# Order of VectorE's and ScalarE's work in the attention slots of a two-layer decoder

### Which function is being tuned?

```
x = x + L0_attn(layernorm(x))          # sign weights with scales, 8 kv heads
x = x + L0_xattn(layernorm(x), ctx)    # 32 heads of 128, q and k RMS-normed
x = x + L0_ffn(layernorm(x))           # block-argmax sparse ffn, 1792 rows
x = x + L1_attn(layernorm(x))          # one kv head, alibi, causal
x = x + L1_xattn(layernorm(x), ctx, ctx, mask)   # 8 kv heads
x = x + L1_ffn(layernorm(x))           # 8 experts, top 2, LoRA
```

### What was edited?

`taken_early` is gone. It let VectorE, ahead of `invert(s - 1)`, take the y item and, where the slot's first part held nothing else and the next slot had a y, the two rows x0 and x1 of the slot's own second part. In its place `soon` leaves ahead of `invert(s - 1)` only y1, in slots whose second part has x3 of the group after next; y0 is taken in its ordinary position, and x0 and x1 at the start of the next slot. The two steps that make the mask's bias move from slot NP + 3 (11) to slot NP (8) of the second build. ScalarE computes the layer norm's root (`scalar_sd`) after it has kept the items of the slot's second part, not before.

```diff
--- before.py
+++ after.py
@@ -423,18 +423,6 @@
 
             return plan[s][part] + ([(0, "o_scale")] if sign and s == 2 and part == 0 else [])
 
-        def taken_early(s, part):
-
-            if s >= SLOTS - 1 or s >= LASTP:
-                return []
-            rows = [item for item in filled(s, 1) if item[1][0] == "x"]
-            ys = [item for item in filled(s, 0) if item[1][0] == "y"] if len(rows) == 2 else []
-            if part == 0:
-                return ys
-            free = all(item in ys for item in filled(s, 0))
-            follows = any(item[1][0] == "y" for item in filled(s + 1, 0))
-            return rows if free and follows and len(rows) == len(filled(s, 1)) and rows[0][1] == "x0" else []
-
         def stats_slots(i):
             late = {NG + 1: {NP * 7 + 2: (0, 1), NP * 7 + 3: (2, 3)}, NG + 2: {NP * 7 + 7: (0, 1), NP * 8: (2, 3)},
                     NG + 3: {NP * 8 + 3: (0, 1), NP * 8 + 4: (2,), NP * 8 + 5: (3,)}}
@@ -645,15 +633,15 @@
                 for item in filled(s, 0):
                     if item[1] == "k":
                         keep(item)
-                for i in range(2, NX):
-                    if s == sd_slot(i):
-                        ln.scalar_sd(eng, i)
                 for item in filled(s, 1):
                     keep(item)
                 if sign and s in EARLY:
                     n = EARLY[s]
                     eng.wait_ge(e_landed.sem, e_landed.at(0, 32 if n < 2 * KC else 48))
                     eng.activation(early_of[n][0], early_of[n][2], ACT.Copy).then_inc(e_hi.sem, 1)
+                for i in range(2, NX):
+                    if s == sd_slot(i):
+                        ln.scalar_sd(eng, i)
                 if pair and 1 <= s <= KC:
                     weight_hi(0, f"o{s - 1}")
                 for g, name in weight_slots(s):
@@ -873,8 +861,7 @@
             for s in range(SLOTS):
                 if s > 0:
                     for item in filled(s - 1, 1):
-                        if item not in taken_early(s - 1, 1):
-                            take(item)
+                        take(item)
                 if s < LASTP:
                     if sign:
                         max_pair(s)
@@ -890,18 +877,17 @@
                 for item in weight_slots(s - 1):
                     if item in BY_VECTOR:
                         weight_lo(item)
-                for item in taken_early(s, 0):
-                    take(item)
-                for item in taken_early(s, 1):
+                soon = [(i, name) for i, name in filled(s, 0) if name == "y1" and (i + 2, "x3") in filled(s, 1)]
+                for item in soon:
                     take(item)
                 if 1 <= s < LASTP + 1:
                     invert(s - 1)
                 if LAG + 2 <= s < LASTP + LAG + 2 and s % 2 == 1:
                     low_o((s - LAG - 2) // 2)
                 for item in filled(s, 0):
-                    if item not in taken_early(s, 0):
+                    if item not in soon:
                         take(item)
-                if pair and s == NP + 3:
+                if pair and s == NP:
                     step(eng.tensor_copy(mbias[:, :], mraw[:, :]))
                     step(eng.tensor_scalar(mbias[:, :], mbias[:, :], 1.0, float(np.finfo(np.float32).max),
                                            ALU.subtract, ALU.mult))
```

### What does the profiler show before the change?

The page is one execution under the profiler, slowest core; times in us unless marked ns, Lnnn a source line. Parts: engine busy times, 40 slices in busy tenths (PEclk is TensorE's granted clock), DMA queues, the critical chain, the costliest instruction groups (busy, mean ns, idle before and its releaser), DMA issues. The chain is left out here.

```text
span 2260.1 us, 39463 instructions
## 1 busy us (share of the span) xinstructions
PE 2193.7 (97%) x15918; PEld 1735.2 (77%) x15918; DVE 1368.4 (61%) x2383; ACT 1016.3 (45%) x1734; POOL 886.8 (39%) x659
## 2 busy tenths in 40 slices
PE   7997999999999999999999999999999999999998
PEld 4775878778787787877878777888887777777776
DVE  7887533343333453433333458797785888888866
ACT  6774543445435454344543452111102656666532
POOL 2675231432414413143231345121122768777711
PEclk9999999999999999999999999999999999999999
DMA  4000111110112101011010113000002000100001
GB/s 165 2 20 21 57 38 38 38 57 19 38 38 75 57 20 38 38 38 56 20 38 36 38 54 110 0 0 0 0 1 75 20 1 16 49 26 11 2 1 75
DMA packets 23032, 80.65 MB, mean 36 GB/s; under 512 B 4048, under 2 KB 6224, under 8 KB 16720
## 3 DMA queue, kind: packets, MB, share of 16 engines
q1 hardware_dynamic: 22864, 78.28, 10.1%
HBM read 74.08 MB, written 4.19 MB: 35 GB/s over the span
## 5 line engine op out<-in xcount | busy, mean ns | idle before, releaser
L2566 PE MATMUL xat_TP<-shared_rounded 128*128 128x512 f32 x1024 | 322.6, 396 | 5.8 <-issue 5.8
L2240 POOL TENSOR_TENSOR xat_T<-xat_T,xat_mask 128x512 f32<-128x512 f32 x64 | 81.5, 1296 | 523.5 <-DVE xat_T L2330 523.5
L104 PE MATMUL xat_G<-xat_xnT_hi,shared_rounded 128*128 128x512 f32 x768 | 249.1, 397 | 0.0
L2227 POOL TENSOR_TENSOR shared_rounded<-shared_landing,shared_rounded 128x2048 fp32r<-128x2048 f32 x39 | 179.5, 4612 | 153.2 <-ACT shared_rounded L2084 153.2
L2566 PEld LDWEIGHTS xat_TP<-shared_rounded 128*128 128x128 f32 x1024 | 187.2, 188 | 58.0 <-issue 22.4
L2357 DVE TENSOR_TENSOR X<-X,xat_TP 128x512 f32<-128x512 f32 x128 | 87.0, 680 | 198.4 <-PE xat_TP L2566 198.3
L2321 DVE RECIPROCAL xat_q_inv_rms<-xat_OT 128x16 f32<-128x16 f32 x32 | 8.3, 258 | 322.5 <-PE xat_OT L2493 322.5
L2566 PE MATMUL xat_TP<-shared_rounded,xat_oT_lo 128*128 128x512 f32 x512 | 199.8, 390 | 0.0
L104 PE MATMUL ffn_H<-shared_rounded 128*128 128x448 f32 (+1 forms) x816 | 180.1, 369 | 3.3 <-DVE ffn_h_kept L1394 2.0
L1326 POOL TENSOR_TENSOR ffn_one_hot<-ffn_one_hot,ffn_block_rank 128x448 f32<-128x448 f32 x64 | 75.3, 1177 | 254.5 <-DVE ffn_one_hot L1375 254.5
L684 POOL TENSOR_TENSOR two_T<-two_T,two_row_max 128x512 f32<-128x512 f32 x128 | 131.6, 1050 | 102.5 <-DVE two_row_max L775 102.2
(11 more groups left out here) (362 smaller groups left out, 5024.3 us busy)
## 6 DMA issues: line engine op xcount, KB each, us to landing
shared_landing<-in_Cq_q SPq DMA_DIRECT2D x16, 1024.0 KB, 4.9
shared_landing<-in_Cq_o SPq DMA_DIRECT2D x16, 1024.0 KB, 4.9
shared_landing<-in_Cq_kv SPq DMA_DIRECT2D x8, 1024.0 KB, 6.9
shared_landing<-in_ctxT_paired SPq DMA_DIRECT2D x4, 1024.0 KB, 6.8
two_ctxT_raw<-in_ctxT SPq DMA_DIRECT2D x8, 512.0 KB, 3.7
shared_landing<-in_w1T SPq DMA_DIRECT2D x8, 448.0 KB, 3.9
shared_landing<-in_w SPq DMA_DIRECT2D x7, 512.0 KB, 3.5
out<-X SPq DMA_DIRECT2D x6, 512.0 KB, 3.0
```

Source lines behind the costliest of these rows:

```text
L104: last = eng.matmul(out, a, b, start=(n == 0), stop=(n == len(steps) - 1))
L2227: return eng.tensor_tensor(w[1][:, :, :], landed[:, :, :], w[0][:, :, :].bitcast(F32), ALU.subtract)
L2240: eng.tensor_tensor(T[:, n, :, :], T[:, n, :, :], mask[:, :].unsqueeze(1).to_broadcast([P, ROWS, SEQ]), ALU.add)\
L2566: last = eng.matmul(TP[m % 2][:, :], x, w, start=(n == 0), stop=(n == len(steps) - 1))
```

### How long did it take before?

| | |
|---|---|
| median of 3 runs | 2263.11 us (2261.86 to 2264.95) |
| the profiled execution | 2261.86 us, span 2260.1 us |
| TensorE (PE) busy | 2193.7 us, 97% |
| VectorE (DVE) busy | 1368.4 us, 61% |
| ScalarE (ACT) busy | 1016.3 us, 45% |
| GpSimd (POOL) busy | 886.8 us, 39% |

### What happened to the run time?

The kernel now needs 0.55% more time.

| | before | after |
|---|---|---|
| median of 5 runs | 2264.95 us (2261.86 to 2265.89) | 2278.05 us (2275.35 to 2282.08) |
| ratio | | 1.0055, 95% interval 1.0043 to 1.0067 |
| span of the profiled execution | 2260.1 us | 2277.7 us |

What follows compares the result with a forecast made beforehand. TensorE was taken to bound the kernel where the change acts. The terms 1.5 (x0 and x1), 0.5 (first attention and y0) and 1.2 us (mask bias) gave 3.2 us slower: 2266 us, range 2261 to 2271.

Steps and rivals of the forecast that it cites:

- ScalarE's root: Layer norm's root, computed later on ScalarE: said to have a slot of room, with no time added to the sum.
- The takes of x0 and x1: Later attentions: y1 slips about 0.45 us behind VectorE's later low halves; 0.3 us in each of five slots, 1.5 us.
- The forecast's way to the other side: Nine slots' earlier reciprocals (1.2 us each) and y0 no longer holding VectorE shorten waits: about 2257 us; faster 0.08.
- The late y0: One slot with an early y0, now taken later: 0.5 us together with the two slots of the first attention.
- The mask bias: Two steps moved ahead of x0 and x1 in the first such slot: about 1.2 us, delaying y1 there fully.

### Why the forecast had the direction and missed the size

The forecast was 2266 us, 3.2 us slower, with a range of 2261 to 2271; measured were 2278 us, 12.5 us slower by the ratio. A slot below is one step of an attention, with the scores of half the heads of one tile.

**The main cause is ScalarE's root, which the forecast priced at nothing.** The prediction said that the later root "has a slot of room". That is true of its reader, VectorE, which in the changed kernel starts on it 4.4 us after it is done (1846.34 against 1841.93), and wrong of ScalarE's own list. With only the root moved, the kernel took 2270.8 us and was 0.31% slower (0.22 to 0.40), 7 us of the 12.5; the changed kernel with only the root put back was 0.18% slower than before instead of 0.55%. The step missed is that the root brings a table load with it, and that both then stand in front of ScalarE's next copy. In the rows below, two_PT is a copy of transposed probabilities (PT), which the product with the values and TensorE's next transposition (two_TP) wait for, and two_qT is the copy of the query product q1. ScalarE before, with the transposition that comes behind these copies:

```profile
1828.91 0.60 ACT L570 ACTIVATE two_PT<-two_TP 128x512 f32<-128x512 f32 x1 [2.76 <-PE two_TP L1034]
1829.52 1.28 ACT L205 ACT_TABLE_LOAD   x1
1830.82 0.30 ACT L205 ACTIVATE two_ln_small<-two_ln_small,headmask_eps 128x4 f32<-128x4 f32 x1
...
1831.66 0.60 ACT L547 ACTIVATE two_qT<-two_G 128x512 f32<-128x512 f32 x1 [0.54 <-PE two_G L104]
1832.15 0.59 ACT L570 ACTIVATE two_PT<-two_TP 128x512 f32<-128x512 f32 x1
1832.76 1.28 ACT L564 ACT_TABLE_LOAD   x1
1834.05 1.15 ACT L564 ACTIVATE two_T<-two_T 128x512 f32<-128x512 f32 x2
...
1836.32 0.60 ACT L570 ACTIVATE two_PT<-two_TP 128x512 f32<-128x512 f32 x1
1837.91 0.60 PE L1034 MATMUL two_TP<-ident,two_T 128*128 128x128 f32 x4
```

And in the changed kernel, the same slots:

```profile
1839.73 0.60 ACT L535 ACTIVATE two_qT<-two_G 128x512 f32<-128x512 f32 x1 [2.15 <-PE two_G L104]
1840.34 1.28 ACT L205 ACT_TABLE_LOAD   x1
1841.63 0.30 ACT L205 ACTIVATE two_ln_small<-two_ln_small,headmask_eps 128x4 f32<-128x4 f32 x1
1841.84 0.58 ACT L558 ACTIVATE two_PT<-two_TP 128x512 f32<-128x512 f32 x1
1842.43 1.28 ACT L552 ACT_TABLE_LOAD   x1
...
1843.73 1.16 ACT L552 ACTIVATE two_T<-two_T 128x512 f32<-128x512 f32 x2
...
1845.99 0.60 ACT L558 ACTIVATE two_PT<-two_TP 128x512 f32<-128x512 f32 x1
1846.49 0.59 ACT L535 ACTIVATE two_qT<-two_G 128x512 f32<-128x512 f32 x1
1846.73 0.63 PE L1020 MATMUL two_TP<-ident,two_T 128*128 128x128 f32 x4 [0.59 <-ACT two_PT L558]
```

Before, load and root filled the time in which ScalarE waited for TensorE's q1 product; 0.54 us of the wait remained. After, ScalarE waits 2.15 us idle and then runs the load and the root with the next PT copy queued behind. From the q1 copy to the second PT copy behind it takes 4.66 us before (1831.66 to 1836.32) and 6.26 us after (1839.73 to 1845.99): 1.6 us, the load and the root. Some of it is slack, and 0.8 us comes out at TensorE, which waits for that copy. Nine slots have such a delay, of 0.8 to 1.6 us each. That the load is what costs, and neither the root's late result nor its own 0.3 us, is shown by the kernel that loads the table early with an extra root of an unused value and still computes the real one late: it took the time of before (2264.65 us, ratio 0.9997, 0.9987 to 1.0006). The number of loads never changed, nine in front of roots and nine in front of exponentials from 1734 to 2198 us of the trace before, and as many in the others: only what they displaced did.

The Trainium skill, page ScalarE: Activation LUTs, section Table sets: the hidden batching unit, puts exp and sqrt in different sets and the cheap functions in every set. The trace agrees: a load stands before the root and another before the next exponential, and none before the copies between them. The section What ACT_TABLE_LOAD costs gives 1283 ns for the load, the number of every load here, and about 1380 ns more for a drain; no such drain shows in these rows, where the load begins 0.01 us after the copy before it ends and the root 0.02 us after the load. The measurement decides: the switch costs 1.30 us here (1829.52 to 1830.82).

**The takes of x0 and x1 were priced rightly.** The forecast was that the output product y1 slips 0.45 us behind VectorE's later low halves of x0 and x1, and that 0.25 to 0.3 us of it comes through, as an existing wait of x3 swallows the rest. From the scores' start to y1 it was 1.60 us before (1850.21 to 1851.81) and 2.05 us after (1859.08 to 1861.13), 0.45 us more. With VectorE's takes alone moved, the kernel took 3.2 us longer; its slots behind x0 and x1 lose 0.22 to 0.28 us each, 1.5 us in six, where the forecast had 0.3 us in five. In the first attention they lose nothing: in the trace of that kernel y1 starts 0.47 us later there, and TensorE's existing wait for the y1 addition falls from 1.06 to 0.57 us. The forecast's way to the other side, that the earlier reciprocals shorten waits, did not show: in that trace no slot gains more than 0.04 us.

**The late y0 was mis-sized.** The forecast gave it and the first attention 0.5 us together. But in that slot TensorE already waited for VectorE. Before, the addition of the output product y0 (X<-X) came 1.2 us after the maxima began, and TensorE waited 0.91 us for it; after, the row sum and the reciprocal stand between, the addition comes at 2.6 us, and TensorE waits 2.12 us. First before, then after:

```profile
2006.27 1.26 DVE L775 TENSOR_REDUCE two_row_max<-two_T 128x8 f32<-128x512 f32 x2
...
2007.45 0.67 DVE L838 TENSOR_TENSOR X<-X,two_G 128x512 f32<-128x512 f32 x1
...
2008.18 0.66 PE L211 MATMUL two_G<-ident,shared_landing 128*128 128x128 f32 x4 [0.91 <-DVE X L838]
```

```profile
2018.95 1.26 DVE L763 TENSOR_REDUCE two_row_max<-two_T 128x8 f32<-128x512 f32 x2
...
2020.13 1.20 DVE L782 TENSOR_REDUCE two_row_sum<-two_T 128x16 f32<-128x1024 f32 x1
...
2021.54 0.63 DVE L826 TENSOR_TENSOR X<-X,two_G 128x512 f32<-128x512 f32 x1
...
2022.22 1.12 PE L211 MATMUL two_G<-ident,shared_landing 128*128 128x128 f32 x4 [2.12 <-DVE X L826]
```

In the changed kernel with only the root put back, this slot costs 1.34 us, the row sum and the reciprocal almost in full.

**The mask bias was priced rightly as work.** 1.2 us were forecast for its two steps in their new slot. In the changed kernel with only the root put back, that slot is 1.60 us late; with VectorE's takes alone moved it is 0.26 us late, so the bias costs 1.34 us. Its second step took 0.97 us there and 0.92 us before. This price rests on the traces: the timed runs of the two kernels (ratios 1.0018 and 1.0014) do not tell them apart.

**TensorE's clock added to some of it.** The changed kernel's slot with the bias lost 3.17 us instead of 1.60. TensorE was idle for 1.74 us before y1 (which starts at 1806.39), and in the rows of this stretch the granted clock (0.88 and 0.69) is below full, that is, part of it ran at the lower of its two levels (1.2 instead of 2.4 GHz):

```profile
1804.00:1808.00 4.00, 2.27 (x25) 1.71 (x22) 3.90 (x8) 1.37 (x3) 2.56 (x3) 0.88 0.00 0
1808.00:1812.00 4.00, 4.00 (x18) 3.16 (x18) 2.27 (x5) 0.53 (x2) 2.05 (x2) 0.69 0.00 0
```

The changed kernel with only the root put back has the same idle 1.74 us in the same slot and keeps the full clock:

```profile
1802.00:1806.00 4.00, 2.26 (x24) 1.68 (x20) 3.90 (x9) 1.23 (x3) 2.42 (x3) 1.00 0.00 0
```

So the same stall was followed by a lower clock in one trace and not in the other, and where it came it was worth 1.6 us. The same happened at the late y0, where the granted clock was 0.57 from 2022 to 2026 us in the changed kernel and 1.00 around the same slot with the root put back. The clock is not the main cause: executions at a mean clock of 0.999 took 2262.1 us before (4 of them) and 2273.9 us after (6), 11.8 us apart, and those at 0.997 took 2265.6 (15) and 2278.0 us (6), 12.4 us apart.

**The sum at full clock** from the traces: roots 2.3 us in the first attention and 6.6 us net in the later ones (7.0 us, part of which the slots behind give back), x0 and x1 1.5, y0 1.3, mask bias 1.3, together 13.0 us, where the timed difference is 12.5 (9.7 to 15.2). Without the roots it is 4.1 us, near the 3.2 us forecast: the terms that the forecast did price give the direction by themselves, and two thirds of the size came from the term that it put at nothing. What stays open is why the root slots cost between 0.8 and 1.6 us; it wasn't tried.

### What carries over to other kernels?

Price a moved ScalarE function with the table load in front of it, and ask what the engine was waiting for at the old place: the same load of 1.28 us was free inside a wait and, with the root's 0.30 us, cost 0.8 to 1.6 us behind it, while the slack of the moved result's reader says nothing about it. If a function must come late, try an unused call of it inside the wait, so that the table is loaded there; here only copies stood between that call and the real one, no second load came, and the 7 us were back. For items that share buffers in turn, follow the engine's list in both directions: which product waits for the bank, and which existing wait swallows the slip.

### What was not expected of the hardware?

The delay from a table load was not paid at once: the transposition right behind it was on time (2.68 us after the scores' start, before and after), and TensorE waited 0.59 us for a copy of probabilities in the slot after, once the load, the root, the reload for exp, two exponentials and the copies between had passed down ScalarE's list. And the same 1.74 us stall of TensorE left the granted clock at 1.00 in one trace and was followed by 0.69 over 4 us in another, a difference of 1.6 us between two kernels that differ only in the place of ScalarE's root.
